# Tiles of 256 rows instead of 384, one transfer for an expert's weights and biases, and rows that carry x1

## The diff under test

- `TILE` is 256: 71 tiles instead of 50, two blocks of 128 rows a tile instead of three.
- An expert's float32r weights (1024 columns) and its biases (132) lie in one tensor `expert_w`, and one transfer brings both; the buffer is given free when the tile's result is ready.
- Each row in `slots` has two more columns, of half the standard deviation and half the mean of x1. `x1_columns` gives both a minus sign, ScalarE forms -x1/2 from the row, VectorE subtracts it from share * bias and adds share * result. The two parts of a token so sum to x1 plus the result, and at the end there is one addition a chunk. The low parts are loaded straight into `x_all`.
- GpSimd computes the two columns for each group (`x1_columns`), three small operations.
- At the start: the first adjacency group comes in two halves, the first half of the first normalisation is taken to its end before the second, and the first two adjacency parts go ahead of the second half's split.
- The pad rows of `slots` and the broadcast of fb2 are issued after the adjacency loads instead of before them.
- In VectorE's step, the scaling of hn goes ahead of the statistics of the next batch.

```diff
-TILE = 384
+TILE = 256
...
-    ROW = D + 3
+    HSTD, HMEAN = D + 3, D + 4
+    ROW = D + 5
...
+    WROW = 2 * H + BROW
...
-        W1e = sb("W1e", [P, E, 2, H], FP32R)
-        W1cur = [sb(f"W1cur{i}", [P, 2, H], FP32R) for i in range(2)]
-        W1cur += [a[:, :, :].rearrange("p (s m) d -> p s (m d)", s=2) for a in (xn_hi, xn_lo)]
+        expert_w = sb("expert_w", [P, E, WROW], FP32R)
+        wcur = [sb(f"wcur{i}", [P, WROW], FP32R)[:, :] for i in range(3)]
+        wcur += [xn_split[:, :, :, :].rearrange("p s t d -> p (s t d)")[:, 0:WROW]]
...
         def _(sp):
-            sp.dma_start(adj_in[0][:, :, :], adj_g[0]).then_inc(s_adj[0], 16)
+            for i in range(2):
+                sp.dma_start(adj_in[0][:, :, i * (N // 2):(i + 1) * (N // 2)],
+                             adj_g[0][:, :, i * (N // 2):(i + 1) * (N // 2)]).then_inc(s_first[i], 16)
...
-            sp.dma_start(biases[:, :, CB2:CB2 + D], fb2[None, :, :].to_broadcast([P, E, D])).then_inc(s_fb2, 16)
...
+            load_group(1)
+            with sp.Fori(2, B) as b:
+                load_group(b)
             sp.wait_ge(s_made, 1)
             for n in range(SPARE):
                 r = E * R + n * TILE
                 sp.dma_start(slots[r:r + TILE, :].rearrange("(p j) c -> p j c", j=J),
                              pad_rows[:, :, :]).then_inc(s_pads, 16)
-            load_group(1)
-            with sp.Fori(2, B) as b:
-                load_group(b)
+            sp.dma_start(biases[:, :, CB2:CB2 + D], fb2[None, :, :].to_broadcast([P, E, D])).then_inc(s_fb2, 16)
...
-            def load_weights(t, k):
-                expert = sp.value_load(table[t:t + 1, 0:1], min_val=0, max_val=E - 1)
+            def load_weights(t, k, expert):
                 wait(sp, s_l1, 4 * (t - 3))
-                sp.dma_start(W1cur[k][:, :, :].bitcast(FP32),
-                             W1e[:, bass.ds(expert, 1), :, :].rearrange("p o s w -> p (o s) w").bitcast(FP32)
-                             ).then_inc(s_W1cur[k], 16)
                 wait(sp, s_reluA, 2 * (t - 3))
                 wait(sp, s_reluD, 2 * (t - 3))
-                wait(sp, s_yb, t - 3)
-                sp.dma_start(bcur[k],
-                             biases[:, bass.ds(expert, 1), :].rearrange("p o w -> p (o w)")
-                             ).then_inc(s_bias[k], 16)
+                wait(sp, s_ye, t - 3)
+                sp.dma_start(wcur[k].bitcast(FP32),
+                             expert_w[:, bass.ds(expert, 1), :].rearrange("p o w -> p (o w)").bitcast(FP32)
+                             ).then_inc(s_W1cur[k], 16)
...
-                sp.dma_start(low_part_in[n], parts_t[:, 0, n * CH:(n + 1) * CH, :]).then_inc(s_low[n], 16)
+                sp.dma_start(x_all[:, n * CH:(n + 1) * CH, :], parts_t[:, 0, n * CH:(n + 1) * CH, :]).then_inc(s_low[n], 16)
...
         def _(act):
-            for i in range(2):
-                normalise(0, i)
-                high_half(0, i)
+            normalise(0, 0)
+            high_half(0, 0)
             high_part(0, 0)
             high_part(1, 1)
+            normalise(0, 1)
+            high_half(0, 1)
...
-                if live(t, 2):
-                    u, ku = t - 2, (k - 2) % 4
-                    act.wait_ge(s_share, u + 1)
-                    act.wait_ge(s_yb, u + 1)
-                    wait(act, s_ysc[ku], added(u // 4) if isinstance(u, int) else (u - ku) * (4 * J))
+                    wait(act, s_ysc[ku], added(u // 4))
                     for j in range(J):
-                        ins = act.activation(ye[ku][:, j, :], yb[ku % 2][:, j, :], ACT.Copy, scale=share[ku][:, j:j + 1])
-                    ins.then_inc(s_ye, 1)
+                        ins = act.activation(ye[ku][:, j, :], slot[ku][:, j, 0:D], ACT.Identity,
+                                             bias=slot[ku][:, j, HMEAN:HMEAN + 1], scale=slot[ku][:, j, HSTD:HSTD + 1])
+                    ins.then_inc(s_hx, 1)
...
+            def x1_columns(q):
+                wait(pool, s_scat[q % 2], (q // 2) * 128)
+                pool.wait_ge(s_rs2, q + 1)
+                order.link(pool.tensor_tensor(half_rstd2[:, :], rstd2[:, :], minus_half[:, 0:GT], ALU.mult))
+                pool.tensor_tensor(rows[q % 2][:, :, :, HMEAN], mv2[:, None, :, 0].broadcast_to([P, 2, GT]),
+                                   minus_half[:, None, 0:GT].broadcast_to([P, 2, GT]), ALU.mult)
+                pool.tensor_tensor(rows[q % 2][:, :, :, HSTD], ve2[:, None, :].broadcast_to([P, 2, GT]),
+                                   half_rstd2[:, None, :].broadcast_to([P, 2, GT]), ALU.mult).then_inc(s_rowx, 1)
...
             dve.wait_ge(s_x0, 16)
             ln1_stats(0, 0)
+            for j in range(GT):
+                ins = dve.bn_aggr(mv1[:, j, :], st1[:, j, :])
+            ins.then_inc(s_mv1a, 1)
             ln1_stats(0, 1)
...
+                if has(g, 1):
+                    scale_hidden(g - 1)
                 if par == 0 and has(g, -2):
...
                     ln1_stats(b + 1, 0)
-                if has(g, 1):
-                    scale_hidden(g - 1)
...
                 if live(t, 2):
                     u, ku = t - 2, (k - 2) % 4
+                    dve.wait_ge(s_hx, u + 1)
+                    for j in range(J):
+                        ins = dve.scalar_tensor_tensor(ye[ku][:, j, :], bcur[ku][:, CB2:CB2 + D], share[ku][:, j:j + 1],
+                                                       ye[ku][:, j, :], ALU.mult, ALU.subtract)
+                    shares.link(ins)
                     dve.wait_ge(s_l2, u + 1)
-                    wait(dve, s_ye, u - 1)
-                    dve.tensor_tensor(yb[ku % 2][:, :, :], ps_2[ku % 2][:, 0:TILE].rearrange("p (j d) -> p j d", d=D),
-                                      bcur[ku][:, None, CB2:CB2 + D].broadcast_to([P, J, D]), ALU.add).then_inc(s_yb, 1)
+                    for j in range(J):
+                        ins = dve.scalar_tensor_tensor(ye[ku][:, j, :], ps_2[ku % 2][:, j * P:(j + 1) * P],
+                                                       share[ku][:, j:j + 1], ye[ku][:, j, :], ALU.mult, ALU.add)
+                    ins.then_inc(s_ye, 1)
...
             for n in range(NCH):
                 dve.wait_ge(s_low[n], 16)
                 xv = x_all[:, n * CH:(n + 1) * CH, :]
-                shares.link(dve.tensor_tensor(xv, xv, low_part_in[n], ALU.add))
                 dve.wait_ge(s_high[n], 16)
                 dve.tensor_tensor(xv, xv, high_part_in[n], ALU.add).then_inc(s_sum, 1)
```

More of the change, by code:

```diff
@@ L85, in build @@
         xn = sb("xn", [P, TPB, D])
-        xn_hi = sb("xn_hi", [P, TPB, D], FP32R)
-        xn_lo = sb("xn_lo", [P, TPB, D], FP32R)
+        xn_split = sb("xn_split", [P, 2, TPB, D], FP32R)
+        xn_hi, xn_lo = [xn_split[:, i, :, :] for i in range(2)]
         aggT = sb("aggT", [P, 2, GTOK], FP32R)
@@ L94, in build @@
         xn2T = sb("xn2T", [P, GTOK])
-        W1e = sb("W1e", [P, E, 2, H], FP32R)
-        W1cur = [sb(f"W1cur{i}", [P, 2, H], FP32R) for i in range(2)]
-        W1cur += [a[:, :, :].rearrange("p (s m) d -> p s (m d)", s=2) for a in (xn_hi, xn_lo)]
+        expert_w = sb("expert_w", [P, E, WROW], FP32R)
+        W1e = expert_w[:, :, 0:2 * H].rearrange("p e (s h) -> p e s h", s=2)
+        biases = expert_w[:, :, 2 * H:WROW].bitcast(FP32)
+        wcur = [sb(f"wcur{i}", [P, WROW], FP32R)[:, :] for i in range(3)]
+        wcur += [xn_split[:, :, :, :].rearrange("p s t d -> p (s t d)")[:, 0:WROW]]
         W2e = sb("W2e", [P, E, H])
-        biases = sb("biases", [P, E, BROW])
         W1_hi = sb("W1_hi", [P, H], FP32R)
@@ L136, in build @@
         rstd2 = sb("rstd2", [P, GT])
+        half_rstd2 = sb("half_rstd2", [P, GT])
         score = sb("score", [P, GT, E])
@@ L191, in build @@
         block_of = [flat[0][:, o:o + J * D].rearrange("p (j d) -> p j d", d=D) for o in at if o + J * D <= flat[0].shape[1]]
[L192 to L195, removed]
+        ye = block_of[0:4]
+        slot = [flat[1][:, i * J * ROW:(i + 1) * J * ROW].rearrange("p (j c) -> p j c", c=ROW) for i in range(4)]
+        W1cur = [w[:, 0:2 * H].rearrange("p (s h) -> p s h", s=2) for w in wcur]
+        bcur = [w[:, 2 * H:WROW].bitcast(FP32) for w in wcur]
         def bank(name):
@@ L218, in build @@
         s_adj = [sem(f"adj_in_sem{i}") for i in range(2)]
+        s_first = [sem(f"first_adj_half_in{i}") for i in range(2)]
+        s_mv1a = sem("first_half_ln1_stats_ready")
+        s_rs1a = sem("first_half_ln1_rstd_ready")
         s_const = sem("const_in")
@@ L258, in build @@
         s_row2 = sem("rows_second_ready")
+        s_rowx = sem("rows_x1_columns_ready")
         s_xT = sem("xn2_transposed")
@@ L282, in build @@
         s_W1cur = [sem(f"W1cur_in{i}") for i in range(4)]
-        s_bias = [sem(f"biases_in{i}") for i in range(4)]
         s_eT = sem("tile_rows_transposed")
@@ L296, in build @@
         s_share = sem("share_ready")
-        s_yb = sem("biased_result_ready")
+        s_hx = sem("half_x1_ready")
```

(87 more changed lines are left out.)

9 lines of the change are left out of this document (3 added, 6 removed).

## The computation

```python
def block(x, adj):                       # x: 8 x 1024 x 128, adj: 8 x 1024 x 1024, all float32
    # graph layer on the layer-normed x
    agg = eps * ln(x) + adj @ ln(x)
    h = silu(rmsnorm(agg @ W1 + b1) * rms_w)          # 128 -> 512
    x = x + h @ W2 + b2                               # 512 -> 128; this is x1
    # mixture of 8 experts on ln(x1), two experts for each token
    scores = ln(x) @ Wg.T + bg
    shares = softmax(top 2 of scores)
    for e in range(8):
        y_e = relu(ln(x) @ F1[e].T + fb1[e]) @ F2[e].T + fb2[e]
        out += shares[e] * y_e
    return x + out
```

## Where the time went without the edit

| what | value |
|---|---|
| median of three runs | 668.68 us |
| profiled execution: its own time / span | 668.13 us / 666.3 us |
| PE busy | 593.0 us (89%) |
| DVE busy | 460.5 us (69%) |
| ACT busy | 359.2 us (54%) |
| POOL busy | 386.0 us (58%) |
| DMA moved | 116.50 MB, mean 175 GB/s |
| granted TensorE clock, mean | 0.97 |

### One profiled run, no edit

The page is one execution under the profiler, slowest core; times in us unless marked ns, Lnnn a source line. Parts: engine busy times, 40 slices in busy tenths (PEclk is TensorE's granted clock), DMA queues, the critical chain, the costliest instruction groups (busy, mean ns, idle before and its releaser), DMA issues.

```text
span 666.3 us, 13831 instructions
## 1 busy us (share of the span) xinstructions
PE 593.0 (89%) x4209; PEld 547.1 (82%) x4209; DVE 460.5 (69%) x1409; ACT 359.2 (54%) x852; POOL 386.0 (58%) x477
## 2 busy tenths in 40 slices
PE   1779998999989999899997589999999999999950
PEld 0568887888878878788887589999999999999950
DVE  2556989889898898988876555565555555555567
ACT  4355585675866748667555334544454445444520
POOL 4221476768767686776774715555555555555560
PEclk9998999999999999999999879999999999999995
DMA  6991342244431444313550566555655555565599
GB/s 232 328 318 50 127 144 94 83 157 160 155 109 62 154 160 160 133 48 138 160 176 21 185 230 211 183 186 193 215 188 178 201 196 182 191 208 186 190 398 305
DMA packets 59888, 116.50 MB, mean 175 GB/s; under 512 B 8527, under 2 KB 35200, under 8 KB 59816
## 3 DMA queue, kind: packets, MB, share of 16 engines
q1 hardware_dynamic: 50200, 97.61, 43.1%
q0 software_dynamic: 8896, 17.00, 7.5%
q10 hardware_dynamic: 720, 1.01, 0.4%
HBM read 61.80 MB, written 25.63 MB: 131 GB/s over the span
## 4 chain that ended last, share of the span: by engine, by line
PE 31%; issue 25%; DVE 21%; ACT 15%; DMA 4%; POOL 2%; SPq 1%; ACTq 0%; DVEq 0%; POOLq 0%
PE ps_t L503 5%; PE ps_y L556 5%; PE ps_agg L496 4%; DVE adjT_lo L1298 4%; ACT adj_in L887 3%; DVE adjT_lo L1070 3%; ACT adjT_hi L744 3%; PE ps_agg L498 3%; PE ps_agg L497 3%; DVE hn L1116 3%; ACT adjT_hi L869 2%; ACT xn L734 2%; PE ps_h L496 2%; DVE hb L1081 2%; PE ps_h L520 2%
## 5 line engine op out<-in xcount | busy, mean ns | idle before, releaser
L1029 POOL DMA_INDIRECT parts<-adj_in,goes x150 | 147.6, 984 | 119.0 <-ACT adj_in L887 82.9
L962 POOL DMA_INDIRECT slots<-rows,dest x128 | 128.4, 1003 | 38.8 <-issue 38.5
L887 ACT ACTIVATE adj_in<-adj_in,share 128x128 f32<-128x128 f32 x150 | 49.4, 392 | 134.9 <-issue 123.5
L1070 DVE TENSOR_TENSOR adjT_lo<-ps_t,adjT_hi 128x512 fp32r<-128x512 f32 x128 | 88.1, 689 | 34.5 <-ACT adjT_hi L744 32.1
L744 ACT ACTIVATE adjT_hi<-ps_t 128x512 fp32r<-128x512 f32 x128 | 76.1, 596 | 62.4 <-PE ps_t L503 62.4
L503 PE MATMUL ps_t<-ident,adj_in 128*128 128x128 f32 x512 | 79.2, 279 | 17.3 <-POOL adj_in L948 17.3
L503 PEld LDWEIGHTS ps_t<-ident,adj_in 128*128 128x128 f32 x512 | 65.6, 144 | 35.0 <-issue 13.8
L496 PE MATMUL ps_agg<-adjT_hi,xn_hi 128*128 128x512 f32 (+1 forms) x152 | 69.3, 456 | 8.1 <-DVE adjT_lo L1070 7.9
L1298 DVE TENSOR_TENSOR adjT_lo<-ps_t,adjT_hi 128x384 fp32r<-128x384 f32 x50 | 27.9, 558 | 62.8 <-ACT adjT_hi L869 62.8
L708 PE MATMUL ps_g<-W2e,hn 128*128 x600 | 71.0, 275 | 0.0
L708 PE MATMUL ps_y<-W2e,hb 128*128 x600 | 71.0, 275 | 0.0
(11 more groups left out here) (214 smaller groups left out, 1308.4 us busy)
## 6 DMA issues: line engine op xcount, KB each, us to landing
adj_in<-in_adj SPq DMA_DIRECT2D x16, 2048.0 KB, 9.6
W1cur<-W1e SPq DMA_DIRECT2D x26, 512.0 KB, 3.1
adj_in<-slots SPq DMA_DIRECT2D x50, 196.5 KB
xn_hi<-W1e SPq DMA_DIRECT2D x12, 512.0 KB, 3.0
xn_lo<-W1e SPq DMA_DIRECT2D x12, 512.0 KB, 3.1
W1e<-parts SPq DMA_DIRECT2D x8, 512.0 KB, 10.5
out<-x_all SPq DMA_DIRECT2D x8, 512.0 KB, 5.9
adj_in<-biases SPq DMA_DIRECT2D x50, 66.0 KB
```

The source lines that it names most:

```text
L887: ins = act.activation(ye[ku][:, j, :], yb[ku % 2][:, j, :], ACT.Copy, scale=share[ku][:, j:j + 1])
L962: pool.indirect_dma_start(out=slots, out_offset=bass.IndirectOffsetOnAxis(ap=dest[q % 2][:, c, j:j + 1], axis=0), in_=rows[q % 2][:, c, j, ...
L1029: pool.indirect_dma_start(out=parts, out_offset=bass.IndirectOffsetOnAxis(ap=goes[u % 8][:, j:j + 1], axis=0), in_=ye[ku][:, j, :], in_off ...
L1070: dve.tensor_tensor(adjT_lo[m % 2][:, :], ps_t[m % 2][:, :], adjT_hi[m % 2][:, :].bitcast(FP32), ALU.subtract).then_inc(s_lo, 1)
```

## Measured

Change in run time: -0.83%.

| what | before | after |
|---|---|---|
| median | 668.56 us (13 runs) | 662.29 us (13 runs) |
| ratio, 95% interval | | 0.9917 (0.9895 to 0.9939) |
| profiled execution: time / span | 668.13 / 666.3 us | 658.65 / 656.8 us |

The kernel became 0.8% faster, 6.3 us by the medians, where 21.7 us were forecast.

A forecast was written before the change was run, and what follows sets the result against it. The prediction took TensorE to bound the second part. From 668.7 us it subtracted 9 (second part), 7 (start), 4 (waits for hn) and 2 (end), giving 647 us, range 634 to 663.

The forecast's parts named there:

- The direction: Whole kernel: faster by over 0.5%, chance 0.87; within that, 0.05; slower, 0.08.
- GpSimd's three new operations: First part, each group: the three small operations stay off the path, so no time was counted for them.
- the tile: Second part: a step of 256 rows takes 3.40 us, two thirds of the 5.10 us for 384 rows.
- VectorE's load: Second part: VectorE is busy 3.0 us of the 3.4 us of each new tile.
- the DMA share: Second part: the DMA engines' busy share rises from 0.57 to about 0.75, and the loads hold.
- The waits for hn: First part: TensorE waits 7.4 us in five waits for scaled hn; the new order gives back 4 to 5 us.
- The rows to be computed: Second part: part-filled last tiles cost less, 48 steps of 5.10 us against 69 of 3.40; 8 to 10 us less.
- The start: First part's beginning: half-wise normalisation, and pad rows and biases moved out of early traffic, together gain 7 us.
- Normalising half first: Start of the first part: takes about 4 us out of the serial normalisation before the first product.
- The end: End of the kernel: the second addition of 1.23 us per chunk goes, but DMA engines are full; 2 us less.
- The way to slower: Second part: weights and rows arrive late, a tile takes 3.9 us, 69 tiles lose 35 us: 681 us; slower, chance 0.08.

## Afterwards

### Why the prediction was wrong in its size

The direction was right. The time, 662.3 us, was within the range of 634 to 663 us by less than a microsecond, but the gain was 6.3 us and not 21.7.

**The main cause of the outcome.** The small tile and the single transfer are enough for the whole gain: added alone to the kernel before, they give 659.4 us, a ratio of 0.9903 (0.9872 to 0.9934), and the full change gives 0.9917. All else in the change comes out at nothing, gains and losses together. The small tile pays only with the single transfer: tiles of 256 rows alone in the kernel before take 691.2 us (1.0365), and splitting the transfer again in the changed kernel takes 703.9 us (1.0588). The reason is SyncE, the engine that issues the loads: with two table reads and three issues a tile it needed 3.88 us, back to back in the chain of waits, where TensorE needs 3.42. The DMA engines were less busy then (0.65 and 0.63) than in the full change (0.71), so they weren't the limit. Leaving out one issue of 0.49 us and what surrounds it brings SyncE under TensorE's time, with 0.2 us a tile to spare. With 384 rows, at 5.10 us a tile, it waited 2 us in each and was in nobody's way. The Trainium skill, in "DMA: Bandwidth & Descriptors", section "Issuing engines are not separate DMA queues", says that the time the sequencer takes to start a transfer "is usually small relative to the DMA itself". An issue took 0.50 us here against 3.1 us for a weight transfer, which agrees, and yet the loop of issues and table reads set the pace.

**The steps that failed.** The prediction put GpSimd's three new operations at nothing, as off the path; they cost some 8 us (3.5 to 4.7 at the same granted clock). It took 9 us from the second part, where 3.8 were won, and 2 us from the end, where it was half a microsecond. These three come near the 15 us that are missing; that they simply add up isn't shown. By the two profiles, where 22 us were forecast and 9.5 seen: at the first tile 11 us were forecast (start and hn) and 5.2 seen, from there to the first load of the results 9 and 3.8, from there to the end 2 and 0.5. Right were the tile, 3.42 us where 3.40 were forecast, and nearly so VectorE's load of 2.8 us a tile (3.0) and the DMA share of 0.70 (0.75).

**The three GpSimd operations, the largest loss.** Without them (two columns set once to constants, so the output lacks x1) the kernel takes 653.6 us, a ratio of 0.9796 (0.9757 to 0.9835), some 8 us less than the full change. In the kernel before, nothing of GpSimd's was on the chain of waits through two middle groups. In the full change its queue paces them: the scatter issues are 22.1% of that chain and the three operations 0.65 us, and leaving them out shortens the two groups by 0.59 us (40.25 against 40.84). The profile of that kernel is 3.4 us ahead at the first tile, after losing 3.3 us at the fifteenth group, where its clock fell and the full change's didn't. At the same mean clock (0.963) the operations cost 3.5 to 4.7 us; the rest of the 8 goes with a clock of 0.966 in the median run against 0.960, and why it is higher isn't shown.

**The waits for hn.** The prediction took 4 to 5 us from the new order of VectorE's work. The wait goes, and in the kernel without the three operations the eleven groups from the third to the fourteenth are 3.7 us shorter than before (221.8 against 225.5), which is near the forecast, though the order wasn't run alone in the kernel before. But in the full change the same groups take 225.3 us: what the order frees, the three operations take. So putting the old order back in the changed kernel leaves the time at 659.2 us (0.9914) and brings no wait back. The two scalings took 2.99 us instead of 0.88 because GpSimd's addition of 2.38 us had begun just before them; the new order moves the scalings ahead of it, and the new operations on GpSimd push the addition behind them, and either is enough. The Trainium skill, in "SBUF — State Buffer", section "Who interferes with whom", says that of VectorE in a two-port mode and GpSimd the later one "fully blocks"; the trace agrees, 2.99 against 0.88 us.

**The rows to be computed.** The prediction took 8 to 10 us from fewer pad rows in the last tiles, as 48 steps against 69, guessing 47 real tiles against 68. Neither count nor reason holds. The reference's routing of these inputs gives the experts 2132, 2654, 2813, 2388, 1346, 1881, 2049 and 1121 rows, which fill 46 tiles of 384 or 69 of 256: both are 17,664 rows, so the part-filled tiles cost the same. But TensorE works through the tiles of pad rows as well, with 150 transposes of 128 rows before and 142 after, that is 50 tiles (19,200 rows) and 71 (18,176). From the first to the last of these transposes it takes 247.2 us before and 240.4 after, 6.8 us less. The end of the kernel doesn't hang on TensorE's last tile, though, but on SyncE's loads of the results, which come in its program behind the loads of the last tile: from the first tile to the first of them 246.0 us before, 242.2 after, 242.4 with only the tile and the single transfer. 3 of the 6.8 us are lost there, as SyncE runs less far ahead (its last issue for a tile ends 1.8 us before that tile's transposes, 3.7 before) and its reads of the counts take longer (3.6 against 2.4 us). With only tile and transfer changed, the third group is also 2.7 us earlier and the first tile 4.4 us; smaller transfers of pad rows are the likely reason, not shown alone.

**The start.** The forecast of 7 us was met at the third group's adjacency product (8.7 us earlier), but not for the reasons given, and it wasn't kept. Normalising half first, counted at 4 us, starts the first product 3.4 us sooner but is worth nothing alone: 667.4 us, a ratio of 0.9997, the first group's product 0.4 us later than before. The start then waits for transfers, 12.5 us in one piece for the next rows of x. The pad rows were not removed from the path but moved: with them and the broadcast of fb2 put back early in the changed kernel the third group comes 3.9 us later, 2.4 us of that come back at the fifteenth, and the time is 658.9 us (0.9875), not above the full change's. Late, they hold up the scatter of rows, and through the row buffer TensorE, by 2.1 us with tiles of 256 rows and 5.2 us with 384. Of the 8.7 us, this order so gives 3.9, and tile and transfer 2.7; the other 2.1 were not traced to one thing. At the first tile the full change is 0.9 us ahead of the kernel that has only the tile and the single transfer, though it was 6.0 us ahead at the third group: the moved pad rows and the three operations lie between.

**The end.** The prediction took 2 us for the addition that goes. From the first load of the low results to the end it was 37.6 us before, 37.1 after, and 37.4 with both additions and the small tile: the DMA engines are full there. About half a microsecond, not two.

**The way to slower** that was named, rows late at 3.9 us a tile and 681 us, is what the small tile alone did, at 3.90 us a tile and 691 us. The prediction gave a queue of transfers without slack as its reason; it was the engine that issues them. The single transfer, which the prediction never costed, is what kept it away.

Left open: why the granted clock is higher without the GpSimd operations, and whether the second part's new arithmetic gains or loses anything by itself, since it was not run alone.

### What to carry to other kernels

Before making tiles smaller, count for one tile the instructions of every engine, those that only issue transfers and read tables too: their cost does not shrink with the tile. Count the padded rows from the real sizes and the tiles from the loop's own bound: a finer tile needn't save any in the part-filled tiles, and loops also run through the tiles that hold nothing. A small operation is off the path only until the wait that hid it is taken away: after removing a limit, ask which serial engine comes next and what has been added to it. Work moved out of a crowded start must land where nobody waits behind it.

### What the runs showed of the hardware

A read of a small table in SBUF into a register took SyncE 0.45 to 1.2 us in the loop shown, and an issue of a transfer with a run-time address 0.34 to 0.50 us. Two scalings of 128x512 on VectorE took 2.99 us when GpSimd's addition of 128x1024 had begun 0.08 us sooner, and 0.88 to 1.35 us when they began first. After TensorE had stood still for 5 us, its granted clock was 0.50 in the next 5 us; after a wait of 2.1 us at the same place it was 0.50 in one profile and full in another. Executions of one kernel differed with their mean granted clock: 652.2 us at 0.969 and 657.7 at 0.960 without the three operations.
